# Stacked attentions with scores three batches ahead and maxima split on GpSimd, and quantised networks by pairs of batches

### What does this kernel compute?

```python
for layer in range(4):
    x = x + mixer[layer](layernorm(x))
    x = x + cross_attention[layer](layernorm(x), context)
    x = x + network[layer](layernorm(x))

# cross attention of layers 0, 1, 3 (16 heads of 8); layer 3 adds an ALiBi bias to the scores;
# the mixer of layer 3 is a self attention of the same form with a sparse causal mask
scores = einsum("bthd,bshd->bhts", q, k) / sqrt(8)
out = softmax(scores) @ v

# cross attention of layer 2: the same softmax, on values exp(p * log|v + shift| - max), and a power mean at the end

# networks of layers 1 and 3 (8-bit tokens, ternary weights, 512 hidden features)
xq = clip(round(x * 127 / max|x|), -128, 127)
h = gelu(xq @ W1 * scales + b1)                              # layer 1
h = relu(xq @ Wgate * scales) ** 2 * (xq @ Wup * scales)     # layer 3
hq = clip(round(h * 127 / max|h|), -128, 127)
out = hq @ W2 * scales
```

### What was edited?

In the stacked attentions the scores are made three batches ahead instead of two. GpSimd splits the maxima, from one of two buffers. For the first three batches of a stage the maxima are not placed in the query stack: a product of 24 rows with a constant table of minus ones (`peak_rows`) is added to the turned product of 48 rows. The middle query and key parts, and the high query part of the second half, are made by VectorE instead of ScalarE, and key copies go out in two halves, in turn with those of the queries.

In the quantised networks the hidden activations are quantised in pairs of batches, between the products of later batches. Passes that clamp on both sides fall away, the first quantisation goes by halves, and in layer 3 ScalarE squares batches 4 to 7, so that GpSimd multiplies for batches 0 to 3 only. A Gelu on a small tile is put ahead of the first use in layer 1. In the diff, cut to its core, `direct` is 3; `unscale(b)` multiplies the product of batch b by its scale, `quantise(p)` takes the maxima and scales of pair p and quantises its two batches in one pass each, and `by_pool` holds batches 0 to 3 in layer 3 and none in layer 1.

```diff
@@ stacked_attention: the placing of the maxima (SyncE)
-                    for b in range(B):
+                    for b in range(direct, B):
                         sync.wait_ge(peaks_copied, done + b + 1)
@@ turned(b, h) on TensorE
+                        rows = stack_rows if b < direct else stack_rows + PARTS
                         for i in range(HB):
                             for t in range(2):
                                 last = pe.matmul(by_batch(4 + t)[:, i],
-                                                 tile_of(key_stack, t, HB * h + i, b, stack_rows + PARTS),
-                                                 tile_of(query_stack, t, HB * h + i, b, stack_rows + PARTS),
-                                                 start=True, stop=True)
+                                                 tile_of(key_stack, t, HB * h + i, b, rows),
+                                                 tile_of(query_stack, t, HB * h + i, b, rows),
+                                                 start=True, stop=b >= direct)
+                                if b < direct:
+                                    tile, pair = slice(TILE * t, TILE * t + PARTS * HH), HB * h + i
+                                    last = pe.matmul(by_batch(4 + t)[:, i],
+                                                     peak_rows[tile, pair:pair + 1].broadcast_to([PARTS * HH, T]),
+                                                     peaksT[tile, b % 2], start=False, stop=True)
@@ the order on TensorE
                     turn_peaks(0)
-                    for b in range(B):
+                    turned(0, 0)
+                    scores(2, 0)
+                    turn_peaks(1)
+                    turned(0, 1)
+                    scores(2, 1)
+                    weigh(0, 0)
+                    scores(3, 0)
+                    scores(3, 1)
+                    for b in range(1, B):
                         turned(b, 0)
-                        if b + 1 < B:
-                            turn_peaks(b + 1)
+                        if b == 1:
+                            turn_peaks(2)
+                        if b + 3 < B:
+                            scores(b + 3, 0)
+                        weigh(b - 1, 1)
                         if b + 2 < B:
-                            scores(b + 2, 0)
-                        if b:
-                            weigh(b - 1, 1)
+                            turn_peaks(b + 2)
                         turned(b, 1)
-                        if b + 2 < B:
-                            scores(b + 2, 1)
-                        if b and not grouped:
+                        if b + 3 < B:
+                            scores(b + 3, 1)
+                        if not grouped:
                             turn_sums(b - 1)
                         weigh(b, 0)
@@ split(b) moves from VectorE to GpSimd
+                        pool.wait_ge(half_max, 2 * (done + b) + 2)
+                        if done + b:
+                            pool.wait_ge(peaks_turned, done + b)
+                        pool.tensor_copy(high, whole).then_inc(part_made, 1)
+                        pool.wait_ge(part_made, at + 1)
+                        pool.tensor_tensor(left, whole, high, ALU.subtract).then_inc(part_made, 1)
+                        pool.wait_ge(part_made, at + 2)
+                        pool.tensor_copy(mid, left).then_inc(part_made, 1)
+                        pool.wait_ge(part_made, at + 3)
+                        pool.tensor_tensor(low, left, mid, ALU.subtract).then_inc(peaks_split, 1)
@@ the query parts (VectorE); before, ScalarE made qhigh1, qmid0 and qmid1 (and kmid)
+                    query_parts_steps(0)
+                    if not early:
+                        key_parts_steps()
+                    query_parts_steps(1)
@@ quantised_ffn, VectorE
-                    for b in range(B):
...
-                    for h in range(2):
...
+                    for b in range(4):
+                        unscale(b)
+                    quantise(0)
+                    unscale(4)
+                    unscale(5)
+                    quantise(1)
+                    unscale(6)
+                    unscale(7)
+                    quantise(2)
+                    quantise(3)
@@ quantised_ffn, GpSimd
-                    for b in range(B if gated else 0):
+                    for b in by_pool:
                         pool.wait_ge(vec_done, V.after(f"s{b}"))
-                        pool.tensor_tensor(hidden[:, b], up_in[:, b % 2], squares[:, b], ALU.mult).then_inc(
+                        pool.tensor_tensor(hidden[:, b], hidden[:, b], squares[:, b], ALU.mult).then_inc(
                             pool_done, G.step(f"t{b}"))
```

More of the change, by code:

```diff
@@ L462, in stacked_attention, with placed @@
             grouped = mask is None and bias is None
+            direct = 3
+            def placed(b):
+                return 32 * (len(range(direct + (direct + b) % 2, B, 2)) * n + (b - direct) // 2 + 1)
             done_grouped = B * stages_so_far["grouped"]
@@ L506, in stack_keys_of @@
                         rows = slice(TILE * t + term, TILE * t + stack_rows, TERMS)
-                        queue.dma_start(key_stack[rows], key_parts[TILE * t:TILE * t + TILE, m]).then_inc(
-                            keys_stacked, 16)
+                        queue.dma_start(key_stack[rows, :, HB * h:HB * h + HB],
+                                        half(key_parts[TILE * t:TILE * t + TILE, m], h)).then_inc(
+                            keys_stacked_second if h else keys_stacked, 16)
             def stack_queries_of(queue, m, h, t):
-                if m == 2:
-                    queue.wait_ge(vec_done, V.after(f"qlow{h}"))
+                if m == 0 and h == 0:
+                    queue.wait_ge(act_done, A.after("qhigh0"))
                 else:
-                    queue.wait_ge(act_done, A.after((f"qhigh{h}", f"qmid{h}")[m]))
+                    queue.wait_ge(vec_done, V.after(f"{('qhigh', 'qmid', 'qlow')[m]}{h}"))
                 for term in range(TERMS):
@@ L521, in stack_queries_of, with stack_copies @@
                             queries_stacked[h], 16)
+            def stack_copies(queue, t):
+                for h in range(2):
+                    for m in range(PARTS):
+                        stack_queries_of(queue, m, h, t)
+                        if not early:
+                            stack_keys_of(queue, m, h, t)
             with nc.Block() as block:
@@ L536, in _ @@
                                            minus_ones[:]).then_inc(keys_stacked, 16)
[L537 to L543, removed]
+                    stack_copies(sync, 0)
                     if not early:
                         ones_ahead(sync, "L3")
-                    for b in range(B):
+                    for b in range(direct, B):
                         sync.wait_ge(peaks_copied, done + b + 1)
@@ L587, in scores @@
                                 pe.wait_ge(keys_stacked, 16 * (2 * TERMS + 2))
+                        if b == HB and h == 0 and not early:
+                            pe.wait_ge(keys_stacked_second, 16 * 2 * TERMS)
+                        if b == 0 and h == 0:
+                            if not early:
                                 pe.wait_ge(vec_done, V.after("ahead_k"))
@@ L762, in _ @@
                     ln_scalar(act)
-                    for h in range(2):
[L764 to L772, removed]
-                    if not early:
[L774 to L780, removed]
+                    act.wait_ge(pe_done, P.after("q0"))
+                    part(act, half(query_parts[:, 0], 0), by_batch(6), q_b).then_inc(act_done, A.step("qhigh0"))
+                    if not early:
+                        act.wait_ge(pe_done, P.after("k"))
+                        part(act, key_parts[:, 0], by_batch(4, 2), k_b).then_inc(act_done, A.step("khigh"))
+                    stack_copies(act, 1)
                     if prepare:
@@ L792, in _ @@
                         exponential(b, 0)
-                        if b + 1 < B:
+                        if b < 2:
                             take_peaks(b + 1)
+                        if b and b + 2 < B:
+                            take_peaks(b + 2)
                         if b and not grouped:
@@ L827, in _, with peak_parts_of, split @@
                         low_ahead(pool, "L3")
+                    def peak_parts_of(m):
+                        return peak_parts[:].rearrange("p (t c) -> p t c", t=2)[:, :, HH * m:HH * m + HH]
+                    def split(b):
+                        high, mid, low = (peak_parts_of(j) for j in range(PARTS))
+                        whole, left = (x.rearrange("p (t q) -> p t q", t=2) for x in (stack_max[:, b % 2], row_rest[:]))
+                        at = 3 * (done + b)
+                        pool.wait_ge(half_max, 2 * (done + b) + 2)
[8 more added lines that the diff above has]
+                        pool.tensor_tensor(low, left, mid, ALU.subtract).then_inc(peaks_split, 1)
```

(203 more changed lines are left out.)

177 lines of the change are left out of this document (61 added, 116 removed).

### Where does the old version spend its time?

How to read it: one execution, slowest core, us unless ns; L and a number is a source line. 1 busy time by engine, 2 the same in 40 slices (tenths; PEclk the granted TensorE clock), 3 DMA queues, 4 the chain that set the end, 5 groups by cost and what they waited for, 6 DMA issues and landing times. The chain is left out here.

```text
span 883.8 us, 13170 instructions
## 1 busy us (share of the span) xinstructions
PE 554.1 (63%) x5110; PEld 306.4 (35%) x5110; DVE 559.3 (63%) x1179; ACT 336.7 (38%) x545; POOL 170.1 (19%) x125
## 2 busy tenths in 40 slices
PE   5999863763741367447545457499955877477633
PEld 2365542442321234223333234343343334133412
DVE  4798956875785468687000368557763685488467
ACT  3156643536473234154232234433312244223333
POOL 1894430000134100103000000006623000300030
PEclk9899995556775655556555557579977587678665
DMA  9300112000011110002000010000003110200000
GB/s 376 148 1 1 37 41 73 4 3 0 0 36 41 41 34 4 1 0 73 6 2 1 27 48 4 1 1 0 1 4 113 49 39 27 72 4 3 2 1 24
DMA packets 20157, 29.65 MB, mean 34 GB/s; under 512 B 3774, under 2 KB 15614, under 8 KB 19454
## 3 DMA queue, kind: packets, MB, share of 16 engines
q1 hardware_dynamic: 15342, 24.08, 8.0%
q10 hardware_dynamic: 4752, 4.72, 1.7%
HBM read 11.56 MB, written 0.52 MB: 14 GB/s over the span
## 5 line engine op out<-in xcount | busy, mean ns | idle before, releaser
L861 DVE TENSOR_REDUCE row_max<-psum 128x8 f32<-128x1024 f32 x80 | 96.7, 1220 | 61.0 <-PE psum L611 60.4
L747 ACT ACTIVATE probsT<-psum 128x1024 f32<-128x1024 f32 x64 | 65.5, 1023 | 83.2 <-PE psum L641 82.8
L337 POOL TENSOR_TENSOR residual<-residual,weights_L 128x1024 f32<-128x1024 f32 x7 | 15.0, 2149 | 265.0 <-DVE normed L308 251.7
L611 PE MATMUL psum<-scratch 48*128 48x128 bf16 x640 | 45.0, 288 | 31.1 <-DMA scratch<-scratch 26.9
L641 PE MATMUL psum<-scratch 51*128 51x128 bf16 x640 | 44.0, 281 | 31.1 <-DMA scratch<-peaksT 28.4
L2197 PE MATMUL psum<-normedT_padded,weights_L 128*128 128x512 f32 x128 | 62.3, 631 | 0.0
L2012 PE MATMUL psum<-scratch,weights_L 128*32 128x8 f32 x1016 | 37.5, 211 | 37.0 <-ACT scratch L2054 37.0
L1980 DVE TENSOR_TENSOR residual<-residual,psum 128x1024 f32<-128x1024 f32 x1 | 1.2, 1221 | 76.0 <-PE psum L2025 76.0
L326 PE MATMUL psum<-weights_C,normed 128*128 128x128 f32 x80 | 19.8, 411 | 46.4 <-DVE normed L308 46.4
L611 PEld LDWEIGHTS psum<-scratch 48*128 48x128 bf16 x640 | 28.0, 125 | 60.1 <-issue 52.2
L661 PE MATMUL psum<-probsT,mean_values 128*18 128x128 f32 x768 | 45.7, 381 | 0.3
(11 more groups left out here) (362 smaller groups left out, 1234.9 us busy)
## 6 DMA issues: line engine op xcount, KB each, us to landing
scratch<-scratch SPq DMA_DIRECT2D x34, 128.0 KB
scratch<-scratch SPq DMA_DIRECT2D x60, 64.0 KB
scratch<-scratch ACTq DMA_DIRECT2D x60, 64.0 KB
weights_L<-in_L SPq DMA_DIRECT2D x1, 3160.0 KB, 19.1
weights_L<-in_L SPq DMA_DIRECT2D x1, 2561.0 KB, 24.7
weights_L<-in_L SPq DMA_DIRECT2D x1, 1958.0 KB, 13.1
weights_L<-in_L SPq DMA_DIRECT2D x1, 1476.0 KB, 6.7
scratch<-ternary_L SPq DMA_DIRECT2D x10, 128.0 KB
```

The source lines that it names most:

```text
L611: last = pe.matmul(by_batch(2 * h + t)[:, i], tile_of(query_stack, t, HB * h + i, b), tile_of(key_stack, t, HB * h + i, b), start=alone, s ...
L747: act.activation(flat(probsT[:, heads]), banks(4, 2) if bias is None else flat(biased_scores[:, heads]), ACT.Exp, scale=scale if bias is N ...
L861: vec.tensor_reduce(out, psum[:, 2 * h:2 * h + 2, :].rearrange("p t (i k) -> p t i k", k=T), AXIS_X, ALU.max).then_inc(half_max, 1)
```

### How fast was the old version?

| | |
|---|---|
| median of 3 runs | 885.25 us (882.6 to 888.13) |
| the profiled execution | 885.57 us, span 883.8 us |
| granted TensorE clock, mean | 0.696 |
| busy: PE, DVE, ACT, POOL | 554.1, 559.3, 336.7, 170.1 us |
| maxima of the scores, L861 (80 reductions) | 96.7 us busy, 61.0 us idle before |
| exponentials, L747 (64) | 65.5 us busy, 83.2 us idle before |
| first scores, L611 (640 products) | 45.0 us busy |
| turned scores, L641 (640 products) | 44.0 us busy |

### What happened to the run time?

Change in run time: +2.4%.

The changed kernel takes 908.87 us (median, 907.82 to 910.21), the kernel before 886.69 us beside it: a ratio of 1.0243, 95% interval 1.0177 to 1.031. It is slower by some 22 us (whether by more than 2% the interval leaves open), where 855 us was forecast.

A forecast was written before the change was run, and what follows sets the result against it. In the five attentions VectorE and TensorE were taken to bind each other in turn. Gains of 13 (split), 6 (added products), 3 (copies) and 8 (networks) sum to 30 us, 885 to 855 us, range 841 to 871.

The forecast's parts named there:

- The added products: In the attentions, a stage's first three batches need no peak-row transfer: 6 of 28.4 us gained despite 16 more products each.
- Moving the split of the maxima to GpSimd: In the five attentions, splitting (32 us in 40 batches) leaves VectorE: 13 us gained, the rest lost to other waits.
- earlier copies: In the attentions, query parts staying on VectorE let copies start some 0.6 us sooner a stage: 3 us in five.
- the 0.6 us a stage: In the attentions, how much sooner copies start when query parts stay on VectorE; 3 us in five stages.
- The networks: Pairs, fewer GpSimd products and clamping passes gain 5 us in the last network, 3 us in the other.
- The strongest way to a slower end: In the attentions, four GpSimd steps of 1.2 us make a split 4.9 us: 917 us; slower by over 1%: 0.05.
- The sum: Over the whole kernel, 13 + 6 + 3 + 8 = 30 us gained, from 885 to 855 us.

### Why was the prediction wrong?

The main cause of the slowdown: the products added for the first three batches have 24 rows and alternate, one by one, with products of 48 rows. At each change of height the next product comes only 0.217 us after the one before, where products of one height follow every 0.05 us. A half batch (eight heads) of 16 products takes 3.47 us. With the added products padded to 48 rows by zeros, and nothing else changed, it takes 0.83 us and the kernel 823.34 us instead of 908.87.

The Trainium skill, TensorEngine Tiling (Array Packing), Key Properties, says that changing the tiling mode, and not just the tile, drains the engine; its section Performance Considerations gives a contraction of 64 rows 2x row tiling and one of 32 rows 4x. The trace agrees in kind: alternating between the upper and the lower rows at one height costs nothing visible (16 products in 0.83 us), and neither does going from 51 to 48 rows (eight products in 0.40 us in the kernel before), while eight products ahead of 24 or of 128 rows take 0.54 us, and single products of 48 and 24 rows in turn 0.217 us each.

Step by step:

- **The added products were counted as a gain of 6 us: 16 more short products a batch, against waits of 28.4 us for copied peak rows.** This is the step that failed. It priced them as short products and put the change of height between neighbours at nothing. The waits did go, but with no added products at all, and the rest of the change kept, the kernel takes 835.21 us, so as ordered they cost about 908.87 - 835.21 = 74 us. At equal height they are worth 835.21 - 823.34 = 12 us, twice the forecast: the idea was right, its order was not.
- **Moving the split of the maxima to GpSimd was to gain 13 us, earlier copies 3 us.** Right in kind, undersized. Without the added products the five attentions fall from 395.0 to 357.3 us, 37.7 us for the split, the scores three batches ahead and the copies together; these were not run apart. The wait of the first scores for the copies fell from 26.9 to 22.6 us in the trace of the changed kernel, which fits the 3 us, though the 0.6 us a stage behind them came from no row. How the rest divides between the split, the order and the granted clock, which was higher in all five stages, stays open.
- **The networks were to gain 5 and 3 us.** They gained 43.1 - 35.7 = 7.4 and 38.2 - 32.0 = 6.2 us: right in kind, about one and a half times and twice the forecast in size.
- **The strongest way to a slower end was given as GpSimd steps of 1.2 us each, 917 us in all.** The time came near that, for another reason. The steps took 0.20 to 0.22 us, a split 1.06 us, and TensorE's weight loads waited 10.7 us for splits, against 33.9 us before; without the added products, where nothing of the kind holds TensorE up, they waited 17.2 us.
- **The sum** of 30 us would have been too small without the failed step: the kernel with products of equal height is 885.88 - 823.34 = 62.5 us faster than the kernel before, and so lies outside the stated range of 841 to 871 us on its other side.

Part of the gain at equal height may be that of the granted clock. In the self attention of layer 3 it was 0.85 with all products of 48 rows, 0.68 in the changed kernel and 0.71 before. The full gain of the attentions from the changed kernel to that one, 430.6 - 345.1 = 85.5 us, exceeds the 30 x 2.64 = 79.2 us estimated for TensorE's time; the clock and shorter waits may hold the rest, and the runs do not part them. Of pairs of heights the traces show only these: 48 and 51 rows follow each other freely, 24 rows beside 48, and 128 rows beside either 48 or 51, do not.

### What carries over to other kernels?

Price an added TensorE product by its place in the order, not by the rate of its neighbours: before interleaving products of different contraction heights, pad the small ones with zeros to the height of the large, or do all of one height first. When a change of many parts loses, read busy time by stage first; the stage in which an engine's busy time grows faster than its instructions points to the part to test first.

### What did the runs show of the hardware?

- Where products of 24 and 48 rows take turns, 0.217 us pass from one change to the next at the lower level of the clock (granted 0.50, 1.2 GHz) with one product between changes, and 0.22 us with two. In a stretch of the self attention with 1.00 granted (2.4 GHz) the same alternation ran at 0.158 us (717.63 to 717.78 to 717.94), so only part of it scaled with the clock.
- Eight products of 51 rows took 0.40 us ahead of products of 48 rows and 0.54 us ahead of one of 128 rows; eight of 48 rows took 0.54 us ahead of products of 24 rows, all with 0.50 granted.
- GpSimd's small steps on 128x16 took 0.20 to 0.22 us, against 0.17 to 0.18 us on VectorE in the kernel before: far from the 1.2 us of its 128x512 products.
- Products of 24 rows whose weights are one column read 128 times ran as quickly as those of 48 rows beside them: eight in 0.54 us, each eight ahead of a change of height.
- In the changed network of layer 3 a clamp of 128x2 on VectorE took 1.20 us (886.24 to 887.44) while GpSimd's products ran until 887.40; the three later ones, with GpSimd idle, took 0.17 us. Why was not tested.
